# Two deformable convolutions on one core: half of the column tents on GpSimd, and another order of work

## What was changed

The Relu(1 - v) of the odd taps (t = 1, 3, 5, 7, so 16 of the 36) moves from ACT to POOL, which computes min(v, 1) instead. VectorE then forms (min(v, 1) - 1) times the row tent, with two instructions, one for each half of the rows, in place of one. The product has the other sign, so POOL turns the sign of these taps' weights `w_d` once for each layer, and the branch for far offsets turns them back. The even taps stay as they were. All four lists of work are new. In PE's list the spreads "x" and "y" of a stage are set closer to their use and are interleaved with "conv", "v" and "w" in other places, as the excerpts show; the taps of stage 2 now run while "conv" of stage 3 does, and "v" of stage 1 stands ahead of "conv" of stage 2. The other two lists follow, and the excerpts leave them out.

```diff
 PE_ORDER = """
...
-x.2@0 conv.1.6 conv.1.7 conv.1.8 x.3@3 y.0@1 y.1@2 y.2@1 y.3@0 y.4@2 y.5@3 x.4@1 x.5@1 y.6@0 y.7@1 x.6@2
-x.7@2 x.8@3 x.9@2 x.10@0 y.8@3 x.11@1 yd.1.0@2 v.0.0@3 v.0.1@0 yd.1.1@2 x.12@1 v.0.2@3 v.0.3@2 v.0.4@0
-v.0.5@1 v.0.6@3 y.9@2 y.10@0 y.11@3 w.0.0@1 w.0.1 w.0.2 w.0.3 w.0.4 w.0.5 w.0.6 w.0.7 w.0.8 x.13@2
-x.14@0 x.15@3 x.16@2 x.17@0 y.12@1 norm.2@3 y.13@1 y.14@3 y.15@2 y.16@1 y.17@3 conv.2.0@0 conv.2.1
...
-w.1.4 w.1.5 w.1.6 w.1.7 w.1.8 x.20@0 x.21@2 y.18@3 y.19@0 x.22@2 x.23@3 x.24@1 y.20@2 y.21@0 norm.3@3
-y.22@2 x.25@0 x.26@1 y.23@3 y.24@2 y.25@0 y.26@3 conv.3.0@1 conv.3.1 conv.3.2 conv.3.3 conv.3.4 conv.3.5
-conv.3.6 conv.3.7 conv.3.8 v.2.0@2 turn.3@0 v.2.1@3 v.2.2@1 v.2.3@2 yd.3.0@0 yd.3.1@3 ym.3.0@1 ym.3.1@0
-v.2.4@2 x.27@1 v.2.5@0 v.2.6@3 flag@1 x.28@2 x.29@0 x.30@2 y.27@1 y.28@0 x.31@3 x.32@2 w.2.0@1 w.2.1
...
+conv.1.6 conv.1.7 conv.1.8 y.0@2 x.3@0 y.1@1 y.2@2 x.4@0 turn.1@3 y.3@1 y.4@0 x.5@2 yd.1.0@3 x.6@2
+yd.1.1@3 y.5@1 x.7@2 y.6@0 x.8@2 y.7@1 y.8@0 x.9@2 y.9@1 x.10@2 v.0.0@0 x.11@2 v.0.1@1 v.0.2@3 x.12@2
+v.0.3@0 v.0.4@1 x.13@2 y.10@3 v.0.5@0 v.0.6@2 x.14@1 y.11@3 y.12@0 w.0.0@2 x.15@1 w.0.1 y.13@3 w.0.2
+x.16@0 y.14@1 w.0.3 y.15@3 w.0.4 x.17@0 y.16@1 w.0.5 y.17@3 w.0.6 w.0.7 w.0.8 v.1.0@0 v.1.1@1 v.1.2@3
+v.1.3@0 norm.2@2 v.1.4@1 v.1.5@3 v.1.6@2 conv.2.0@0 conv.2.1 conv.2.2 conv.2.3 conv.2.4 conv.2.5
...
+conv.2.6 conv.2.7 conv.2.8 w.1.0@1 w.1.1 w.1.2 w.1.3 w.1.4 w.1.5 x.18@3 ym.2.0@2 ym.2.1@0 w.1.6 w.1.7
+x.19@3 w.1.8 yd.2.0@2 yd.2.1@0 x.20@3 turn.2@2 x.21@1 norm.3@3 x.22@1 y.18@3 y.19@2 conv.3.0@0 conv.3.1
+y.20@3 conv.3.2 conv.3.3 x.23@1 conv.3.4 conv.3.5 conv.3.6 x.24@2 conv.3.7 y.21@1 y.22@3 conv.3.8 x.25@2
+turn.3@1 y.23@0 x.26@3 y.24@2 yd.3.0@1 x.27@3 y.25@0 yd.3.1@1 y.26@2 x.28@3 flag@0 ym.3.0@1 x.29@3
...
 POOL_ORDER = """
-pow.0 cols.0 pow.1 cols.1 pow.2 cols.2 pow.3 cols.3 fpow.0 fpow.1
+pow.0 cols.0 neg.0 neg.1 pow.1 cols.1 clamp.1 clamp.3 clamp.5 clamp.7 clamp.10 clamp.12 clamp.14
+clamp.16 pow.2 cols.2 clamp.19 clamp.21 pow.3 cols.3 clamp.23 clamp.25 clamp.28 clamp.30 clamp.32
+clamp.34 fpow.0 fpow.1
 """
...
@@ -483,10 +487,20 @@
                 wait_taken(pool, "fv", p)
                 nc.gpsimd.tensor_tensor(fin[:, p, 5:6], fin[:, p, 4:5], minus_half[:, :], ALU.pow).then_inc(fin_rstd, 1)
 
+            def clamp(n):
+                wait_taken(pool, "x", n)
+                v = xa[:, n % XA_BUFS, :, :]
+                nc.gpsimd.tensor_scalar(v, v, 1.0, 0.0, ALU.min, ALU.max).then_inc(pool_tents, 1)
+
+            def negate(l):
+                pool.wait_ge(wd_here[l], 16)
+                v = w_d[l][:, 1:TAPS:2, :]
+                nc.gpsimd.tensor_scalar(v, v, -1.0, 0.0, ALU.mult, ALU.add).then_inc(wd_ready, 1)
+
             def columns(m):
                 by_columns(pool, nc.gpsimd.tensor_copy, m)
 
-            part = {"pow": power, "fpow": final_power, "cols": columns}
+            part = {"pow": power, "fpow": final_power, "cols": columns, "clamp": clamp, "neg": negate}
             pool.wait_ge(cleared, 1)
             for name, at, _ in parse(POOL_ORDER):
                 part[name](*at)
@@ -577,7 +591,7 @@
             def column_tents(n):
                 wait_taken(act, "x", n)
                 v = xa[:, n % XA_BUFS, :, :]
-                nc.scalar.activation(v, v, ACT.Relu, bias=1.0, scale=-1.0).then_inc(xu_ready, 1)
+                nc.scalar.activation(v, v, ACT.Relu, bias=1.0, scale=-1.0).then_inc(act_tents, 1)
 
             def values(m, j):
                 wait_full(act, "v", m, j)
@@ -600,6 +614,7 @@
                 n_pe, n_act, n_dve = g_steps(l)
                 tab, mine, dv, pe_n = (v[m - STAGES] for v in (g_tab, g_act, g_dve, g_pe))
                 act.wait_ge(late_here, 16)
+                act.wait_ge(restored, LAYERS)
                 with act.Fori(0, TAPS) as k:
                     act.wait_ge(pe_n, n_pe * k + 1)
                     for to, src in ((g_x, ax), (g_y, ay), (g_m, am)):
@@ -793,14 +808,23 @@
                     dve.wait_ge(cleared, 9 + 5 * (m % 2))
                     if m >= 2:
                         wait_full(dve, *after_value(m - 2))
-                dve.wait_ge(xu_ready, n + 1)
+
+                before = (TAPS // 2 + 1) * m + (t + 1) // 2 if t % 2 == 0 else (TAPS // 2) * m + t // 2
+                dve.wait_ge(pool_tents if t % 2 else act_tents, before + 1)
                 wait_full(dve, "y", n)
-                a, b = divmod(t, 3)
-                at = 6 * a + b
-                nc.vector.tensor_tensor(
-                    s[m % 2][:, :, at:at + 9 * (ROWS - 1) + 1:9, b:b + W],
-                    xa[:, n % XA_BUFS, :, :].rearrange("p h (r c) -> p h r c", c=W),
-                    both(("y", n)).rearrange("p h (r c) -> p h r c", c=W), ALU.mult).then_inc(frees("y", n), 1)
+                if t % 2:
+                    for h in range(2):
+                        ins = nc.vector.scalar_tensor_tensor(
+                            out=weights_at(s[m % 2], h, t), in0=pixels(xa[:, n % XA_BUFS, h, :]), scalar=1.0,
+                            in1=pixels(ps[:, bank(("y", n), h), 0:HALF]), op0=ALU.subtract, op1=ALU.mult)
+                    ins.then_inc(frees("y", n), 1)
+                else:
+                    a, b = divmod(t, 3)
+                    at = 6 * a + b
+                    nc.vector.tensor_tensor(
+                        s[m % 2][:, :, at:at + 9 * (ROWS - 1) + 1:9, b:b + W],
+                        xa[:, n % XA_BUFS, :, :].rearrange("p h (r c) -> p h r c", c=W),
+                        both(("y", n)).rearrange("p h (r c) -> p h r c", c=W), ALU.mult).then_inc(frees("y", n), 1)
 
             def values(m, j):
                 wait_full(dve, "v", m, j)
@@ -907,6 +931,11 @@
             for name, at, _ in parse(DVE_ORDER):
                 part[name](*at)
             with dve.If(far(dve)):
+                for l in range(LAYERS):
+                    wait_full(dve, "w", PAIRS * l)
+                    wait_full(dve, "w", PAIRS * l + 1)
+                    v = w_d[l][:, 1:TAPS:2, :]
+                    nc.vector.tensor_scalar(v, v, -1.0, None, ALU.mult).then_inc(restored, 1)
                 for m in range(STAGES, 2 * STAGES):
                     if where(m)[0]:
                         n = stat_of(m)
@@ -1061,7 +1090,7 @@
             def sums(m, t):
                 l, p = where(m)
                 if t == 0:
-                    pe.wait_ge(wd_here[l], 16)
+                    pe.wait_ge(wd_ready, l + 1)
                     for j in range(len(VALUES)):
                         wait_taken(pe, "v", m, j)
                     take("w", m)
```

More of the change, by code:

```diff
@@ L71 @@
 PE_ORDER = """
-warm.0@3 norm.0@0 warm.1@3 conv.0.0@1 conv.0.1 turn.0@2 norm.1@3 conv.0.2 conv.0.3 conv.0.4 conv.0.5 conv.0.6 conv.0.7
-conv.0.8 turn.1@0 conv.1.0@2 conv.1.1 conv.1.2 x.0@3 x.1@1 yd.0.0@0 conv.1.3 conv.1.4 yd.0.1@3 conv.1.5
-x.2@0 conv.1.6 conv.1.7 conv.1.8 x.3@3 y.0@1 y.1@2 y.2@1 y.3@0 y.4@2 y.5@3 x.4@1 x.5@1 y.6@0 y.7@1 x.6@2
-x.7@2 x.8@3 x.9@2 x.10@0 y.8@3 x.11@1 yd.1.0@2 v.0.0@3 v.0.1@0 yd.1.1@2 x.12@1 v.0.2@3 v.0.3@2 v.0.4@0
-v.0.5@1 v.0.6@3 y.9@2 y.10@0 y.11@3 w.0.0@1 w.0.1 w.0.2 w.0.3 w.0.4 w.0.5 w.0.6 w.0.7 w.0.8 x.13@2
@@ L77 @@
-x.14@0 x.15@3 x.16@2 x.17@0 y.12@1 norm.2@3 y.13@1 y.14@3 y.15@2 y.16@1 y.17@3 conv.2.0@0 conv.2.1
-conv.2.2 conv.2.3 conv.2.4 conv.2.5 conv.2.6 conv.2.7 conv.2.8 v.1.0@2 turn.2@1 v.1.1@3 v.1.2@0 v.1.3@2
-ym.2.0@1 v.1.4@3 v.1.5@0 v.1.6@1 ym.2.1@2 yd.2.0@3 yd.2.1@0 w.1.0@1 w.1.1 x.18@2 x.19@3 w.1.2 w.1.3
-w.1.4 w.1.5 w.1.6 w.1.7 w.1.8 x.20@0 x.21@2 y.18@3 y.19@0 x.22@2 x.23@3 x.24@1 y.20@2 y.21@0 norm.3@3
-y.22@2 x.25@0 x.26@1 y.23@3 y.24@2 y.25@0 y.26@3 conv.3.0@1 conv.3.1 conv.3.2 conv.3.3 conv.3.4 conv.3.5
@@ L82 @@
-conv.3.6 conv.3.7 conv.3.8 v.2.0@2 turn.3@0 v.2.1@3 v.2.2@1 v.2.3@2 yd.3.0@0 yd.3.1@3 ym.3.0@1 ym.3.1@0
-v.2.4@2 x.27@1 v.2.5@0 v.2.6@3 flag@1 x.28@2 x.29@0 x.30@2 y.27@1 y.28@0 x.31@3 x.32@2 w.2.0@1 w.2.1
-y.29@0 y.30@3 w.2.2 y.31@2 w.2.3 y.32@0 w.2.4 x.33@3 w.2.5 w.2.6 y.33@2 x.34@3 w.2.7 x.35@0 w.2.8 y.34@3
-y.35@2 fm.0@0 v.3.0@3 v.3.1@2 v.3.2@0 v.3.3@3 v.3.4@2 v.3.5@0 v.3.6@3 fv.0@2 w.3.0@0 w.3.1 w.3.2 w.3.3
-w.3.4 w.3.5 w.3.6 w.3.7 w.3.8 fm.1@3 fv.1@2
+warm.0@3 norm.0@0 warm.1@3 conv.0.0@1 conv.0.1 conv.0.2 conv.0.3 conv.0.4 conv.0.5 conv.0.6 conv.0.7 conv.0.8 norm.1@2
@@ new lines @@
+turn.0@3 x.0@0 yd.0.0@1 yd.0.1@2 conv.1.0@3 x.1@0 conv.1.1 conv.1.2 conv.1.3 conv.1.4 conv.1.5 x.2@1
+conv.1.6 conv.1.7 conv.1.8 y.0@2 x.3@0 y.1@1 y.2@2 x.4@0 turn.1@3 y.3@1 y.4@0 x.5@2 yd.1.0@3 x.6@2
+yd.1.1@3 y.5@1 x.7@2 y.6@0 x.8@2 y.7@1 y.8@0 x.9@2 y.9@1 x.10@2 v.0.0@0 x.11@2 v.0.1@1 v.0.2@3 x.12@2
+v.0.3@0 v.0.4@1 x.13@2 y.10@3 v.0.5@0 v.0.6@2 x.14@1 y.11@3 y.12@0 w.0.0@2 x.15@1 w.0.1 y.13@3 w.0.2
+x.16@0 y.14@1 w.0.3 y.15@3 w.0.4 x.17@0 y.16@1 w.0.5 y.17@3 w.0.6 w.0.7 w.0.8 v.1.0@0 v.1.1@1 v.1.2@3
@@ L87 @@
+ym.3.1@2 v.2.0@0 v.2.1@1 x.30@2 v.2.2@3 v.2.3@0 v.2.4@1 v.2.5@3 y.27@0 x.31@2 y.28@1 y.29@0 v.2.6@3
```

(33 more changed lines are left out.)

## What the kernel has to compute

```python
x = x + _L0_conv_ref(_gn(x), w_off0, b_off0, w_def0, b_def0)
x = x + _L1_conv_ref(_gn(x), w_off1, b_off1, w1, b1, gamma, beta)

# _deform_conv_layer: a 3x3 convolution gives an offset (y, x) for each of the 9 taps and pixels
py = base_y + ky + off_y
px = base_x + kx + off_x
# y0, x0 are their floors, wy1 = py - y0, wx1 = px - x0
val = corner(y0, x0, wy0 * wx0) + corner(y0, x0 + 1, wy0 * wx1) \
    + corner(y0 + 1, x0, wy1 * wx0) + corner(y0 + 1, x0 + 1, wy1 * wx1)
out = jnp.einsum('bckhw,ock->bohw', val, w_def.reshape(-1, C, K2))
# the second layer also multiplies val by sigmoid(mask), and ends in a norm over all of an
# image's channels and pixels, gamma, beta and a relu
```

## Baseline

| | |
|---|---|
| time, median of 3 runs | 133.21 us (131.72 to 133.98) |
| the profiled execution's own time | 133.98 us |
| its span in the trace | 132.2 us |
| PE busy | 107.7 us (81%) |
| DVE busy | 75.3 us (57%) |
| ACT busy | 73.5 us (56%) |
| POOL busy | 12.0 us (9%) |
| mean granted clock of TensorE | 0.926 |
| chain that ended last: PE, ACT, issue, DVE | 63%, 13%, 11%, 8% |

### Profiler output for the unedited kernel

How to read it: one execution, slowest core, us unless ns; L and a number is a source line. 1 busy time by engine, 2 the same in 40 slices (tenths; PEclk the granted TensorE clock), 3 DMA queues, 4 the chain that set the end, 5 groups by cost and what they waited for, 6 DMA issues and landing times.

```text
span 132.2 us, 3938 instructions
## 1 busy us (share of the span) xinstructions
PE 107.7 (81%) x1641; PEld 69.0 (52%) x1641; DVE 75.3 (57%) x154; ACT 73.5 (56%) x120; POOL 12.0 (9%) x28
## 2 busy tenths in 40 slices
PE   6999999655799896799999868999869949979200
PEld 4757665222338564466576525875636734855100
DVE  0351164795468919912646599637898882452540
ACT  3002147999967609702777999328899762542020
POOL 8350400000000000500000002300000000010000
PEclk9999999996589999779999999999999995999965
DMA  4991495900000000000355000004550000002002
GB/s 107 366 398 68 89 227 116 235 13 0 5 0 5 2 0 7 0 5 0 77 127 139 0 5 0 5 0 84 129 129 5 0 0 7 0 5 89 0 7 99
DMA packets 9941, 8.43 MB, mean 64 GB/s; under 512 B 5440, under 2 KB 8896, under 8 KB 9920
## 3 DMA queue, kind: packets, MB, share of 16 engines
q1 hardware_dynamic: 9488, 7.87, 22.2%
q10 hardware_dynamic: 432, 0.27, 0.7%
HBM read 6.36 MB, written 1.77 MB: 62 GB/s over the span
## 4 chain that ended last, share of the span: by engine, by line
PE 63%; ACT 13%; issue 11%; DVE 8%; POOL 1%; POOLq 0%; DVEq 0%; ACTq 0%
PE ps L1057 19%; PE ps L995 15%; PE ps L1073 11%; ACT xa L575 7%; PE ps L974 4%; DVE s L800 3%; PE ps L955 3%; PE ps L1040 3%; ACT xa L580 2%; PE ps L1027 2%; ACT val L588 2%; PE ps L1007 1%; DVE val L400 1%; PE ps L1010 1%; PE ps L989 1%
## 5 line engine op out<-in xcount | busy, mean ns | idle before, releaser
L800 DVE TENSOR_TENSOR s<-xa,ps 128x576 f32<-128x576 f32 x36 | 26.0, 748 | 5.2 <-PE ps L1040 2.5
L400 DVE COPY val<-ps 128x294 f32<-128x294 f32 (+5 forms) x24 | 16.4, 715 | 20.6 <-PE ps L1057 20.4
L1057 PE MATMUL ps<-s,xw 64*64 64x228 f32 (+5 forms) x480 | 27.7, 380 | 0.3 <-DVE s L800 0.3
L575 ACT ACTIVATE xa<-ps 128x576 f32<-128x576 f32 x36 | 22.5, 645 | 8.4 <-PE ps L1027 7.8
L580 ACT ACTIVATE xa<-xa 128x576 f32<-128x576 f32 x36 | 24.0, 680 | 0.4
L1057 PEld LDWEIGHTS ps<-s,xw 64*64 64x64 f32 x480 | 17.4, 142 | 7.9 <-issue 3.5
L995 PE MATMUL ps<-xpad,w_o 64*64 64x288 f32 x288 | 21.5, 441 | 0.0
L1073 PE MATMUL ps<-val,w_d 64*64 64x288 f32 x288 | 20.0, 408 | 1.0 <-DVE fin L852 0.8
L588 ACT ACTIVATE val<-ps 128x504 f32<-128x504 f32 (+4 forms) x16 | 12.4, 803 | 7.1 <-PE ps L1057 6.9
L995 PEld LDWEIGHTS ps<-xpad,w_o 64*64 64x64 f32 x288 | 13.1, 146 | 5.5 <-issue 2.2
L1040 PE MATMUL ps<-yh,soon 64*64 64x288 f16 x144 | 11.2, 297 | 5.3 <-ACT xa L575 2.2
(11 more groups left out here) (68 smaller groups left out, 92.0 us busy)
## 6 DMA issues: line engine op xcount, KB each, us to landing
xw<-z SPq DMA_DIRECT2D x16, 200.0 KB, 3.7
z<-xt SPq DMA_DIRECT2D x8, 128.0 KB, 2.1
x_l<-x SPq DMA_DIRECT2D x2, 288.0 KB, 4.5
w_o<-w_off SPq DMA_DIRECT2D x2, 288.0 KB, 5.0
w_d<-w_def SPq DMA_DIRECT2D x2, 288.0 KB, 6.2
out<-res SPq DMA_DIRECT2D x4, 144.0 KB, 1.8
soon<-c_soon SPq DMA_DIRECT2D x1, 432.0 KB, 5.4
late<-c_late SPq DMA_DIRECT2D x1, 432.0 KB, 7.1
```

Source lines behind the costliest of these rows:

```text
L400: eng_copy(val[m % 2][:, :, top:end, left:right], src).then_inc(frees("v", m, j), 1)
L575: nc.scalar.activation(xa[:, n % XA_BUFS, :, :], both(("x", n)), ACT.Abs).then_inc(frees("x", n), 1)
L800: nc.vector.tensor_tensor(s[m % 2][:, :, at:at + 9 * (ROWS - 1) + 1:9, b:b + W], xa[:, n % XA_BUFS, :, :].rearrange("p h (r c) -> p h r c" ...
L1057: last = mm(to, xw[m % 2][64 * i:64 * i + 64, GRID * row + w, :], s[m % 2][64 * i:64 * i + 64, h, top:end, a:c], start=True, stop=True)
```

## A guess before measuring

PE was taken to bound most of the kernel, ACT the taps running by themselves; gains of 1.6, 0.8, 1.3 and 1.5 us made 5.2, so 133.2 minus 5.2 gave 128.0 us, between 124.0 and 132.5.

## Measured

The kernel now needs 6.5% less time.

The kernel after takes 124.47 us (median of 12 runs, 123.11 to 125.91), the kernel before 133.24 us (12 runs, 131.72 to 134.33): 8.8 us less, a ratio of 0.9348 with a 95% interval of 0.9305 to 0.939. The profiled execution after took 124.81 us. A ratio compares the faster executions of each kernel, those within 1.5% of its fastest one.

A forecast was written before the change was run, and what follows sets the result against it.

The forecast's parts named there:

- ACT bounds the stretch of taps, and taking clamps off it shortens that stretch by 1.6 us: Stretch from 24 to 35 us: ACT busy 10.73 of 11.00 us; fewer clamps there cut it from 11.0 to about 9.4 us.
- the next limit, DVE at about 9.3 us: First stretch, 24 to 35 us: DVE's work rises from 8.45 to about 9.3 us and becomes the next limit there.
- The two other stretches of taps give some 1.5 us together: Stretches of taps other than those from 24 and 76 us: some 1.5 us gained together.
- The stretch from 76 us has a convolution between its taps, about 1.3 us.: The 6 us stretch from 76 us: stage 3's convolution now stands between its taps, gaining about 1.3 us.
- PE keeps more of its clock, about 0.8 us: The 9 us behind the first stretch: better fed PE keeps more clock than 0.86, gaining about 0.8 us.
- DVE pays 2.5 to 4 us; POOL has room.: Odd taps: two DVE instructions replace one, costing 2.5 to 4 us over 16 taps; POOL has room for the clamps.
- the way to the slower side: All stages: slow POOL clamps delay odd products, DVE's 4 us fall on the path, PE idles; 135.5 us, chance 0.08.
- The term for the order: No term had this name; the nearest is the two other stretches of taps, some 1.5 us together.

## Looking back

### Why the prediction was right in direction and range, and wrong in its main cause

The forecast was 128.0 us between 124.0 and 132.5; measured were 124.47 us, close to the lower end, and 8.8 us under the kernel before, where 5.2 were forecast.

**The main cause is the order of work between the first layer's sums for the first pair of images (stage 0) and those for the second pair (stage 1).** From the first matmul of the one to that of the other the kernel before took 25.7 us and the one after 17.6. These are 8.1 of the 10.6 us between the two spans; some of it is work that now stands behind, where the kernel is 2.3 us longer, so 5.8 us are left. The new order with all clamps left on ACT took 125.66 us, a ratio of 0.9425 to the kernel before where the whole change has 0.9348: 7.7 of 8.7 us. The kernel after with two pieces of the order put back (the left-over taps behind the sums of stage 0, the values of stage 1 behind the second layer's first convolution) took 130.22 us, a ratio of 0.9753: 5.4 us of the gain gone. What the rest of the order brings wasn't taken apart. The mechanism: the second layer's input norm keeps its convolution waiting for 5.1 us from the end of the first sums. Before, the left-over taps filled that time and kept PE busy for 3.96 of 5.90 us; after, the values of stage 1 fill it (6.73 of 7.00 us), and the taps ride between the matmuls of the sums, where they cost about 1.4 us. Either piece needs the other: without both the kernel took 130.22 us, with the taps in the sums alone 133.34, with the values ahead alone 131.66, with both 124.47. In the kernel before, the values moved ahead gave 138.68 us, but the row spreads of stage 2 moved with them, and most of that loss lies where these now stand.

**"ACT bounds the stretch of taps, and taking clamps off it shortens that stretch by 1.6 us": true only together with the new order.** ACT was busy for 10.73 of 11.00 us in a stretch of the kernel before, and that was taken as its limit. With the tents moved and the order kept, ACT's work from the first product to the first values fell from 11.09 to 8.50 us, and the stretch only from 11.5 to 11.2 us; the kernel took 132.09 us, a ratio of 0.9937, 0.8 us gained. ACT was nearly full and yet part of a ring: PE waited for ACT, ACT waited 2.2 us for PE's column spreads, which stand in fixed order in PE's own list, and DVE waited for POOL. That this ring held the stretch is argued from the waits. With the new order and the clamps on ACT the stretch took 11.5 us, with both 9.6 us, and DVE was then busy for 9.37 us of it: the gain of 1.9 us and the next limit, DVE at about 9.3 us, are those that were forecast. Over the whole kernel the tents then brought about 1 us, and the intervals of the two ratios (0.9321 to 0.9528, 0.9305 to 0.939) overlap, so that part isn't clear of noise.

**"The two other stretches of taps give some 1.5 us together": the term that was mis-sized.** One of them was the stretch ahead of the second layer's convolution. It was priced by the clamps in it, not by what else could stand there. The region around it gave 5.8 us, and with the clamps moved and the old order it kept its 25.7 us.

**The time up to the first product stood at nothing in the sum.** In the two profiles it fell from 23.8 to 21.4 us. Part of that is one execution's luck: with the same instructions up to there other kernels needed up to 23.0 us, and with the old order between 22.3 and 23.8. What gave the rest stays open.

**"The stretch from 76 us has a convolution between its taps, about 1.3 us."** Of this little was left. The part behind the first matmul of the sums of stage 1 holds that stretch, and it is 2.3 us longer than before, with about 3 us of work moved into it (a turn of 1.4 us and four row spreads of 0.4 us), so I estimate a gain of 0.7 us. The convolution of stage 3 took 7.0 us at a clock of 0.76 there. With the order alone it took 5.3 us at 1.00, and the same part was only 0.7 us longer than before, which by the same estimate is a gain of 2.3 us. So a gain of that kind is there with the order alone, and in the profiled execution of the kernel after most of it was lost at that clock. Whether it comes from this convolution's new place isn't shown.

**"PE keeps more of its clock, about 0.8 us": right in kind.** In the stretch that it was said of, from the first values to the first sums, the clock rose from 0.88 to 1.00 and the time fell from 9.2 to 8.7 us, 0.5 us. More came elsewhere: before, the granted clock was 0.74 while the second layer's first convolution ran, and it took 6.0 us; after, 1.00 and 4.6 us. That is 1.4 us in one place. In the kernel after with the values put behind it, the same convolution took 7.3 us at 0.61, after PE had worked 0.62 of 5.1 us: an uncovered wait is paid twice. The Trainium skill, "TensorE: Matmul & The Clock Gate", section "What's actually happening", says that a monitor sets the clock to either of two levels, 1.2 or 2.4 GHz, by how busy PE has lately been. The traces agree, with 0.61 behind that wait and 1.00 where the values cover it.

**"DVE pays 2.5 to 4 us; POOL has room."** DVE paid less: two half products take 0.81 us together against 0.75 for one whole, about 1 us over 16 taps (0.06 each), where 0.9 to 1.0 us had been estimated from an instruction of the same kind that takes 0.52 us. POOL's clamp took 0.667 us, about half of the 1.23 us of the copy that it was judged by, so the way to the slower side never opened. The Trainium skill, "GPSIMD Engine Reference", section "Engine selection", has elementwise work of one input on POOL at about line rate. The trace agrees roughly for the clamp: 667 ns for 576 elements, against 0.45 us for a DVE instruction of one input on as many. The strided copy, at 1.24 us, doesn't fit it.

That the total fell within the range is in part luck. The term for the order was too small by over 4 us, and the start stood at nothing; against that, most of what the tents gained in their own stretches, 3.2 us with the new order, was lost again further on.

### What to carry to other kernels

A long wait on a chain of small steps, like a norm between layers, should be covered by the densest work at hand, and thin work (spreads that wait for other engines) belongs between the matmuls of a dense block; price such a wait with the clock that the next block loses behind it. An engine that is busy for 10.73 of 11.00 us isn't shown by that alone to be the limit: in a ring of four engines with lists in fixed order, look at who waits for whom, and expect relief of one engine to bring little (0.8 us here) until the lists are drawn up anew. And pieces of an order don't have prices of their own: of two that belong to the same wait, either one alone was worth nothing here, and both together 5.4 us.

### What the runs showed of the hardware

POOL and DVE got in each other's way where DVE read two tiles of SBUF. From the timeline of the kernel after, start, duration and instruction:

```profile
35.00 0.67 POOL L493 TENSOR_SCALAR xa<-xa 128x576 f32<-128x576 f32 x1 [2.53 <-ACT xa L589]
35.19 0.79 DVE L802 TENSOR_TENSOR yl<-ya,yh 128x288 f16<-128x288 f32 x1
...
67.08 0.77 DVE L802 TENSOR_TENSOR yl<-ya,yh 128x576 f16<-128x576 f32 x1
67.21 1.05 POOL L483 TENSOR_TENSOR rstd<-gvar,minus_half 128x1 f32<-128x1 f32 x1
```

The subtraction on 288 columns takes 0.45 us elsewhere in this kernel and 0.79 us beside POOL's clamp: its end is 0.31 us behind the clamp's. POOL's power takes 0.55 to 0.75 us at the other three norms and 1.05 us here, beside DVE's subtraction; it ends 0.41 us behind it, and it stands on the path to the norm of stage 3. The products, with one input in SBUF and one in PSUM, took 751 ns beside the clamps against 748 ns before, so they weren't held up. The Trainium skill, "SBUF — State Buffer", section "SBUF: two separate sides", states this: of a GpSimd instruction that reads SBUF and a DVE instruction with two SBUF inputs, whichever starts first holds the shared ports for the whole instruction, and the other is blocked. The trace agrees on both sides of it, as either engine was the later one once. The later one ended sooner behind the first than it takes by itself, by 0.14 us in both cases (0.31 against 0.45, 0.41 against 0.55).

A strided copy on POOL (1.24 us for 576 columns) was no guide to a clamp in place on the same size (0.67 us). And PE's busy share just ahead of a block didn't tell whether the block would lose its clock: with the order alone PE came to the convolution of stage 3 after 1.41 busy of 3.40 us and ran it at 1.00; in the kernel after it came there after 1.32 of 3.10 us and ran it at 0.76.
